# Eight split tiles a step in an eight-core interaction network, with ScalarE's finishing work moved

## The edit

One more layer 1 tile is split (eight rather than seven), with other tiles chosen: 1, 2, 4, 5, 7, 12, 13, 15 rather than 1, 4, 8, 9, 11, 14, 15. The two pairs of plain tiles of layer 1 are now 8-9 and 10-11, right behind the next step's layer 0. The first eight units hold tiles 0 to 7, where they held 0 to 8. ScalarE finishes layer 0 one unit earlier, writes the direct half of layer 0 two units behind that and the direct half of layer 1 one unit behind the other half, and does the eight layer 2 sums in four pieces of two, one a unit.

```diff
-L1_UNITS = ((0, 1, PLAIN), (1, 1, CUT), (2, 1, PLAIN), (3, 1, PLAIN),
-            (4, 1, CUT), (5, 1, PLAIN), (6, 2, PLAIN),
-            (8, 1, CUT), (9, 1, CUT), (10, 1, PLAIN), (11, 1, CUT),
-            (12, 2, PLAIN), (14, 1, CUT), (15, 1, CUT))
+L1_UNITS = ((0, 1, PLAIN), (1, 1, CUT), (2, 1, CUT), (3, 1, PLAIN),
+            (4, 1, CUT), (5, 1, CUT), (6, 1, PLAIN), (7, 1, CUT),
+            (8, 2, PLAIN), (10, 2, PLAIN), (12, 1, CUT), (13, 1, CUT), (14, 1, PLAIN), (15, 1, CUT))
...
-    ACT_Z0, ACT_Z1, ACT_R, ACT_SUM, CHUNKS = 3, 3, 6, 6, 8
+    ACT_Z0, ACT_Z1, ACT_R, ACT_SUM, CHUNKS = 2, 3, 6, 6, 8
+    R_CHUNKS, ACT_DIRECT = 4, 2
...
+            def finish_direct0(s):
                 if s >= 2:
                     act.wait_ge(summed, (s - 1) * CHUNKS)
                 nc.scalar.activation(direct[H:O, s % 2, :], Z0[H:O, :], ACT.Relu,
...
                 last.then_inc(z1h_ready, 1)
-                if s == STEPS - 1:
-                    return
+
+            def finish_direct1(s):
+                z = Z1[s % 2]
                 nc.scalar.activation(direct[0:H, s % 2, :], z[0:H, :], ACT.Relu,
                                      bias=bias_sb[0:H, B_1:B_1 + 1]).then_inc(z1_free, 1)
...
-            def finish_layer2(s):
-                act.wait_ge(s_done, s + 1)
-                if s:
-                    act.wait_ge(zsx_ready, s)
-                for g in range(G_ROWS):
+            def finish_layer2(s, c):
+                if not c:
+                    act.wait_ge(s_done, s + 1)
+                    if s:
+                        act.wait_ge(zsx_ready, s)
+                for g in range(c * G_ROWS // R_CHUNKS, (c + 1) * G_ROWS // R_CHUNKS):
...
-                last.then_inc(rs_ready, 1)
+                if c == R_CHUNKS - 1:
+                    last.then_inc(rs_ready, 1)
...
                     if q == END[0][s] + (ACT_Z0 if s else 0):
                         finish_layer0(s)
+                    if q == END[0][s] + (ACT_Z0 + ACT_DIRECT if s else 0):
+                        finish_direct0(s)
                     if q == END[1][s] + ACT_Z1:
                         finish_layer1(s)
+                    if s < STEPS - 1 and q == END[1][s] + ACT_Z1 + ACT_DIRECT - 1:
+                        finish_direct1(s)
...
-                    if s < STEPS - 1 and q == END[1][s] + ACT_R:
-                        finish_layer2(s)
+                    if s < STEPS - 1 and 0 <= q - END[1][s] - ACT_R < R_CHUNKS:
+                        finish_layer2(s, q - END[1][s] - ACT_R)
```

## The program it belongs to

```python
e = stack([tbl_f[ids[:, f]] for f in range(32)], axis=1)      # 2048 x 32 x 32
# h, x: B x F x D
for i, (W, b) in enumerate(zip(Ws, bs)):                       # O = 128, 128, 1
    z = einsum('bhd,bmd,ohm->bod', h, x, W.reshape(O, H, F))
    z = relu(z + b[None, :, None])
    if i < n_layers - 1:
        half = O // 2
        h, direct = (z[:, :half, :], z[:, half:, :])
    else:
        direct = z
    directs.append(direct)
z = sum(concatenate(directs, axis=1), axis=-1)
h = concatenate([z, dense_ctx], axis=1)
h = maximum(h @ W_top1 + b_top1, 0.0)
h = maximum(h @ W_top2 + b_top2, 0.0)
y = h @ W_top3
```

## Where the time went without the edit

| | before |
|---|---|
| median of 3 runs | 332.14 us (331.9 to 355.75) |
| the profiled execution's own time | 333.29 us |
| its span, slowest core | 331.5 us (cores 324.8 to 331.5) |
| PE busy | 307.6 us, 93% |
| DVE busy | 271.6 us, 82% |
| ACT busy | 191.4 us, 58% |
| POOL busy | 112.9 us, 34% |
| granted TensorE clock of the cores | 0.974 to 0.984 |

### One profiled run, no edit

How to read it: one execution, slowest core, us unless ns; L and a number is a source line. 1 busy time by engine, 2 the same in 40 slices (tenths; PEclk the granted TensorE clock), 3 DMA queues, 4 the chain that set the end, 5 groups by cost and what they waited for, 6 DMA issues and landing times.

```text
span 331.5 us, 3406 instructions; the slowest of 8 cores (324.8 to 331.5 us)
## 1 busy us (share of the span) xinstructions
PE 307.6 (93%) x912; PEld 171.1 (52%) x912; DVE 271.6 (82%) x240; ACT 191.4 (58%) x692; POOL 112.9 (34%) x104
## 2 busy tenths in 40 slices
PE   1893994899999999999999999999999999999997
PEld 0361433456555555556555645564556555555574
DVE  1343457799999989998999899999999899988840
ACT  1120311235896569666867687748684778478532
POOL 3781580024832583148423852286100000000000
PEclk9998797999999999999999999999999999999997
DMA  6557799959946894479565975598369800500000
GB/s 169 155 119 150 167 188 196 217 149 209 210 108 163 174 232 119 129 158 206 114 173 136 200 140 160 129 196 154 109 152 204 169 15 22 169 0 0 3 0 0
DMA packets 18245, 45.26 MB, mean 137 GB/s; under 512 B 4001, under 2 KB 10034, under 8 KB 16178
## 3 DMA queue, kind: packets, MB, share of 16 engines
q1 hardware_dynamic: 12450, 29.68, 39.7%
q0 software_dynamic: 4400, 12.06, 17.5%
q10 hardware_dynamic: 1376, 3.30, 3.8%
HBM read 29.31 MB, written 3.15 MB: 98 GB/s over the span
## 4 chain that ended last, share of the span: by engine, by line
PE 78%; DMA 3%; DVE 2%; ACT 2%; issue 1%; SPq 0%; DVEq 0%; ACTq 0%
PE Z_even L740 29%; PE Z_odd L740 27%; PE Z L740 15%; DMA hs<-hs 3%; PE G L752 2%; PE Z_odd L793 2%; PE S L760 1%; DVE low L639 1%; ACT r L514 1%; PE Z L720 1%; PE Z L766 1%; PE Z_even L766 1%; DVE raw L631 1%; ACT high L466 1%; DVE plain L631 0%
## 5 line engine op out<-in xcount | busy, mean ns | idle before, releaser
L466 ACT ACTIVATE high<-raw 128x1024 fp32r<-128x1024 f32 (+1 forms) x64 | 63.6, 1001 | 89.9 <-DVE raw L631 89.6
L422 POOL DMA_INDIRECT gath<-table,rows_sb x64 | 93.7, 1463 | 17.3 <-issue 17.0
L631 DVE TENSOR_TENSOR plain<-xs,hs 128x1024 f32<-128x1024 f32 (+1 forms) x56 | 85.3, 1523 | 0.2
L631 DVE TENSOR_TENSOR raw<-xs,hs 128x1024 f32<-128x1024 f32 x56 | 67.5, 1218 | 6.2 <-DMA hs<-hs 6.0
L639 DVE TENSOR_TENSOR low<-raw,high 128x1024 fp32r<-128x1024 f32 x56 | 68.4, 1222 | 3.7 <-ACT high L466 3.6
L740 PE MATMUL Z_odd<-plain,w_sb 128*128 128x512 f32 x144 | 66.1, 595 | 0.0
L740 PE MATMUL Z_even<-plain,w_sb 128*128 128x512 f32 x144 | 65.9, 595 | 0.0
L740 PE MATMUL Z<-plain,w_sb 128*128 128x512 f32 x128 | 60.2, 614 | 6.0 <-DVE plain L631 6.0
L503 ACT ACTIVATE direct<-direct 128x32 f32<-128x32 f32 x224 | 47.6, 214 | 0.2
L631 DVE TENSOR_TENSOR plain<-xs,y 128x2048 f32<-128x2048 f32 (+1 forms) x18 | 36.8, 2049 | 9.8 <-DMA xs<-fields_scratch 6.4
L740 PEld LDWEIGHTS Z<-plain,w_sb 128*128 128x128 f32 x128 | 25.0, 197 | 32.9 <-issue 24.9
(11 more groups left out here) (75 smaller groups left out, 265.6 us busy)
## 6 DMA issues: line engine op xcount, KB each, us to landing
hs<-hs SPq DMA_DIRECT2D x24, 448.0 KB
xs<-fields_scratch SPq DMA_DIRECT2D x15, 512.0 KB, 10.6
xs<-fields_scratch POOLq DMA_DIRECT2D x14, 512.0 KB, 7.3
fields_scratch<-gath SPq DMA_DIRECT2D x24, 128.0 KB, 2.2
xf<-fields_scratch SPq DMA_DIRECT2D x8, 256.0 KB, 5.5
y<-fields_scratch SPq DMA_DIRECT2D x14, 128.0 KB, 2.7
y<-fields_scratch POOLq DMA_DIRECT2D x14, 128.0 KB, 3.6
xf<-fields_scratch POOLq DMA_DIRECT2D x7, 256.0 KB, 5.3
```

The costliest lines, as they stand in the source:

```text
L422: nc.gpsimd.indirect_dma_start(gath[:, slot, g * D:(g + 1) * D], None, table, bass.IndirectOffsetOnAxis(rows_sb[:, at:at + 1], 0)).then_in ...
L466: nc.scalar.activation(to, src, ACT.Copy).then_inc(high_done, 1)
L631: nc.vector.tensor_tensor(to, in0, in1, ALU.mult).then_inc(done[KIND[q]], 1)
```

## Timing with the edit

Change in run time: +1.8%.

| | before | after |
|---|---|---|
| ratio of the times | 1 | 1.0176 (95% interval 1.0147 to 1.0206) |
| undisturbed runs | 331.9, 331.92, 332.14 us | 337.69, 337.98 us |
| span of the profiled execution | 331.5 us | 336.2 us |
| length of a middle step | 34.13 us | 34.81 us |

A later set of runs of the same kernel gave 1.0221 (1.0119 to 1.0323). The kernel became 5.8 us slower, past the upper end of the range (336.8 us). The two profiled executions are 4.7 us apart, as the one of the kernel before took 333.29 us, more than the three runs in the table.

What follows compares the result with a forecast made beforehand. Past the start TensorE was taken to bound the kernel. From 332.1 us, a TensorE path 0.2 us shorter and 1.3 us of last-step stalls gave 332.1 - 0.2 + 1.3 = 333.2 us, range 329.8 to 336.8.

Steps and rivals of the forecast that it cites:

- The cost of a split tile: Layer 1 on TensorE: 1.39 us against 1.72 for a plain tile, so the eighth frees 0.33 us a step, 2.6 in all.
- VectorE's work: Each step: the added low part, 1.13 us, raises VectorE from 32.62 to 33.75 us in a step of 33.80.
- its waits: VectorE, some seven steps: 1.5 us idle each, 10.5 us, set against 7.9 us more work; part are waits no order removes.
- ScalarE's shorter delays: Middle steps: moved layer 2 sums and direct halves shorten them, but TensorE has no idle time there for them to remove.
- The point in step 0 that stays: TensorE's wait for the last low part before layer 0 still ends at 64.83 us; tiles behind it take 2.05 us more.
- The tail: Last step, without a next layer 0: VectorE's work is denser than TensorE's, so 1.3 us of stalls were added.
- The strongest rival: Start moves too and VectorE keeps its lead: the full 2.6 us comes off, 329.5 us; no chance of its own.
- The slower tail: VectorE sets the pace through several steps, near 338 us; no chance of its own.

## Afterwards

### Why the prediction was wrong

**What made the kernel slower.** A step went from 34.13 to 34.81 us, although TensorE needs 0.33 us less in it. In every step VectorE has 33.72 us of work, and it waits 1.04 us for ScalarE's `high` copy of tile 12, which stands behind the two `hs` copies (2.24 us), which wait for the end of layer 0 on TensorE, which waited 0.68 us for VectorE's low part of tile 7. This ring is the main cause: of the 4.7 us between the two profiled executions, the six steps hold 4.0 us. Making it 1.1 us longer, with the direct half of layer 0 moved directly behind the `hs` copies and no work added, raised the wait from 1.03 to 2.17 us, the step from 34.80 to 35.90 us and the time from 339.2 to 347.4 us. Making it shorter, with split tile 7 ahead of plain tile 6, lowered the wait to 0.63 us, the step to 34.35 us and the time to 331.9 and 332.9 us, level with the kernel before (332.1); of the 6.7 us that the traces show for it, the middle steps hold 2.2 to 2.7 us, and most of the rest is a wait in step 0 that went.

**The cost of a split tile, right.** 1.39 us for 1.72, so 0.33 us a step. Five plain and three split tiles come to 12.77 us by that, and the chain of the changed kernel shows 12.78 us for them. The recorded busy time of a step, 34.15 us, seems to contradict it, but starts tell more than ends here, since the profile models the ends of matmuls. In the changed kernel's timeline, a plain and a split tile, from the start of the plain one to the start of what follows, first where data was ready, then with tiles 6 and 7 ahead of a layer 0:

```profile
81.26 1.88 PE L749 MATMUL Z_even<-plain,w_sb 128*128 128x512 f32 x4
...
84.37 1.88 PE L749 MATMUL Z_odd<-plain,w_sb 128*128 128x512 f32 x4
...
94.97 1.88 PE L749 MATMUL Z_odd<-plain,w_sb 128*128 128x512 f32 x4
...
99.08 3.59 PE L749 MATMUL Z<-plain,w_sb 128*128 128x512 f32 x8
```

The same ten matmuls take 3.11 us in one place and 4.11 us in the other. So TensorE loses 1.00 us there, where the profile records an idle time of 0.67 us, and 34.81 - 1.00 = 33.81 us are work, against the 33.80 forecast.

**VectorE's work, right; its waits, wrong.** The prediction put VectorE at 33.75 us in a step of 33.80 (measured 33.72) and said that its slack was gone, but then counted its 1.5 us of idle time as room for the added work and gave the stalls 1.3 us, all in the last step. This is the step that failed. Idle time is room only where it is not a wait that the new order keeps or makes. With the slack gone VectorE's wait lengthens the step: work plus its one wait is 34.74 us in the changed kernel, 35.83 with the ring made longer, 34.29 with tile 7 first, and 34.31 in a quiet step with the `hs` copies two units later, and the steps are 34.80, 35.90, 34.35 and 34.37 us, each 0.06 to 0.07 us above. The term should have been 1.0 us in each step (34.81 for the 33.80 forecast), 6.1 us over the six between the layer 0 starts.

**ScalarE's shorter delays, the blind spot.** The prediction said that they have no idle time of TensorE to remove in a middle step. That looked at what the moved ScalarE work frees, not at what now stands in front of what. Before, the `high` copies of tiles 9 and 11 came ahead of the `hs` copies, and VectorE waited only 0.46 us for the next one, tile 14's:

```profile
139.66 1.06 ACT L466 ACTIVATE high<-raw 128x1024 fp32r<-128x1024 f32 x1 [0.73 <-DVE raw L631]
...
141.19 2.25 ACT L475 ACTIVATE hs<-Z,bias_sb 64x1024 f32<-64x1024 f32 x2 [0.48 <-PE Z L740]
...
145.70 1.22 DVE L639 TENSOR_TENSOR low<-raw,high 128x1024 fp32r<-128x1024 f32 x1 [0.46 <-ACT high L466]
```

The change put four plain tiles there, and the first copy, tile 12's, came behind `hs`. With the seven split tiles of before, the moved ScalarE work left the time at 1.002 (0.9975 to 1.0064), though VectorE waited up to 3.5 us a step: on that chip it had 4 us of slack.

**The point in step 0 that stays, nearly right.** TensorE's wait for the last low part ahead of layer 0 was to end at 64.83 us as before; it ended at 63.71 us, and at 62.79 us in the later trace. The product ahead of it was said to wait for its loads; it began at 60.22 and 59.31 us for 61.35, and what it waited for is not settled: the profile names nothing in the first two traces, TensorE in the later one and the load with tile 7 first. That five plain and three split tiles stand behind it for three and four was counted rightly, but the wait also grew, to 1.94 and 3.10 us from 1.41, and after the longer one the clock fell (below).

**The tail, too high.** Behind the last next-step layer 0 the forecast comes to 1.7 us of moved work (2.05 us of tiles less 0.33) plus 1.3 us of stalls; measured 1.8 us together. The stalls were in the middle steps.

**The strongest rival, not met.** The start was to move too, and ScalarE's shorter delays were to let VectorE keep its lead (329.5 us). The start did move, by 1.1 us; the lead was lost. The slower tail that was named, VectorE setting the pace through several steps near 338 us, is what came (337.8). It had no chance of its own; slower by over 2% had 0.07, and the measured 1.8% falls just short of that.

**The busiest engine and the one that sets the pace.** The Trainium skill, "Perfetto Trace Analysis", section "Identifying the Most-Contended Engine", takes the engine with the highest occupancy for the one to improve, with a caveat for TensorE. By busy time that would be TensorE here (92% against VectorE's 83%), and the change did relieve it, by 0.33 us a step. By the measured steps VectorE with its waits had taken over.

**What stays open.** Whether the new order alone, with seven split tiles, costs anything at full clock: it measured 1.0105 (1.0074 to 1.0137) on the chip of lower clock, with a 3.00 us wait in step 0. That is 3.6 us, and which part of it is the wait and which the moved tiles was not tried. What VectorE's remaining wait of 0.63 us with tile 7 first would take to remove was not tried either. How much of the gain of that order is the ring's and how much step 0's is read from the traces; no run separates them.

### What to carry to other kernels

When a change takes the last slack of an engine, stop counting its idle time and list its waits: for each, ask in the new order what stands in front of the instruction that ends it, on its own queue. A move on a third engine that is only 60% busy can then set the pace. Before moving it back, follow what else hangs on it: here later `hs` copies freed the `high` copies and delayed the next step's loads, and reordering two tiles, which moved nothing on ScalarE or SyncE, was the better change.

### What the runs showed of the hardware

One chip granted less TensorE clock in the same steady work. Stretches of the run with seven split tiles there, TensorE busy in all of them (stretch, its length, the busy time of TensorE, its weight loads, VectorE, ScalarE and GpSimd; the clock is third from the end):

```profile
141.00:144.00 3.00, 3.00 (x8) 1.46 (x7) 3.00 (x2) 1.73 (x17) 0.00 (x0) 0.81 0.57 122
...
150.00:153.00 3.00, 3.00 (x9) 1.33 (x8) 3.00 (x4) 1.23 (x2) 0.00 (x0) 1.00 0.96 231
```

With TensorE busy before and after, 0.81 of the 2.4 GHz level was granted for some microseconds in a step and the full level in between. With tile 7 first a step took 36.03 us there and 34.35 us on the other chip, and the kernel before took 345.24 us there and 332.14 us on the other. A kernel that VectorE paces at full clock is paced by TensorE there, which is why variants have to stand beside each other on one chip. The Trainium skill, "TensorE: Matmul & The Clock Gate", section "Seeing it yourself", tells of a peak-current limiter that grants 13/16 (0.81) once three cores of a die run dense matmuls; this chip's rows agree in the level, but the profiled cores of the kernel before and of the changed kernel kept 1.00 in the middle steps shown, with all eight cores at work.

A stall can cost twice. In the later trace of the changed kernel, the stretch after the 3.10 us wait in step 0:

```profile
63.45:68.07 4.62, 4.62 (x9) 1.94 (x8) 4.62 (x3) 0.55 (x1) 0.00 (x0) 0.65 0.61 191
```

A mean of 0.65 lies between the 1.2 and the 2.4 GHz level, and the eight matmuls of layer 0 took 5.18 us in place of 3.60. The stretch behind it, from 68.07 us, had 1.00 again. Not every wait did this: after the one of 1.94 us in the first trace the eight matmuls took 3.59 us, and after one of 2.02 us in the run with the `hs` copies two units later they took 4.92 us, and the clock of that step was 0.95.
